# Attention output product split into three fp32r passes, with the turn of the probabilities ahead of the query products

### What is the reference?

```python
x = layer_norm(ctx, ln_m_g, ln_m_b)             # 64 rows of memory per sequence
lat = layer_norm(latents, ln_l_g, ln_l_b)       # 64 rows of latents per sequence
q = lat @ Wq                                    # 16 heads of 64
k, v = split(concatenate([x, lat], axis=1) @ Wkv)
dots = einsum('bhid,bhjd->bhij', q, k) * 64 ** -0.5
attn = softmax(dots, axis=-1)                   # over 128 keys
out = einsum('bhij,bhjd->bhid', attn, v)        # then heads merged
return out @ Wout
```

### What does the change do?

`a_O` becomes three fp32r matmuls: high part of the values times high part of the probabilities, low times high, high times low. ScalarE writes the high part of the turned probabilities (`pT_hi`) between the second and third of the four exponentials of unit s+2, and VectorE the low part (`pT_lo`, a subtraction) where it had the copy. GpSimd makes high and low parts of the values, one operation each per step, and adds the shift in place. On TensorE the four transposes `a_T` move from behind the query products `a_Q` to ahead of them. The second half of the expert weights is now loaded once all products `a_O` are done (before: all scores).

```diff
+        kvh, kvl = ([a.at(f"kv_{n}{j}", [P, AB, D], w3_at + 10 * P * E + 4096 * j + 2048 * i, F32R) for j in range(2)] for i, n in enumerate(("hi", "lo")))
...
-            sp.wait_ge(s_S, LAST)
+            sp.wait_ge(s_O, LAST)
             weights(1)
...
                     n, p2, u, there = unit(k, par, s)
                     if there:
-                        pe.wait_ge(s_ptc, n + 1)
+                        pe.wait_ge(s_ptl, n + 1)
                         at_least(pe, s_ol, n - 1)
-                        pe.matmul(psO[u % 2][:, :], kvtok[p2][:, u % AB, :], pt[u % 2][:, :], start=True, stop=True).then_inc(s_O, 1)
+                        if u == 0:
+                            pe.wait_ge(s_kvl, k + 1)
+                        kh, kl = kvh[p2][:, u % AB, :], kvl[p2][:, u % AB, :]
+                        for i, (l, r) in enumerate(((kh, pth), (kl, pth), (kh, ptl))):
+                            last = pe.matmul(psO[u % 2][:, :], l, r[u % 2][:, :], start=(i == 0), stop=(i == 2))
+                        last.then_inc(s_O, 1)
...
+                    n, p2, u, there = unit(k, par, s + 1)
+                    if there:
+                        pe.wait_ge(s_pn, n + 1)
+                        at_least(pe, s_ptl, n)
+                        for c in range(4):
+                            last = pe.transpose(psT[:, c * P:c * P + P], pn[u % 2][:, c, :], t["ident"][:, :])
+                        last.then_inc(s_T, 1)
+
                     n, p2, i, there = piece(k, par, s)
...
-                    n, p2, u, there = unit(k, par, s + 1)
-                    if there:
-                        pe.wait_ge(s_pn, n + 1)
-                        at_least(pe, s_ptc, n)
-                        for c in range(4):
-                            last = pe.transpose(psT[:, c * P:c * P + P], pn[u % 2][:, c, :], t["ident"][:, :])
-                        last.then_inc(s_T, 1)
                     if s == 0 and front:
-                        pe.wait_ge(s_kvtok, k + 2)
+                        pe.wait_ge(s_kvn, (AB + 2) * (k + 2))
...
-                            last = pe.transpose(psX[:, b * P:b * P + P], kvtok[1 - par][:, b, :], t["ident"][:, :])
+                            last = pe.transpose(psX[:, b * P:b * P + P], kvn[:, b, :], t["ident"][:, :])
...
-                        for c in range(4):
+                    for c in range(4):
+                        if c == 2 and unit(k, par, s + 1)[3]:
+                            act.wait_ge(s_T, k * UNITS + s + 2)
+                            at_least(act, s_O, k * UNITS + s)
+                            act.activation(pth[1 - u % 2][:, :], psT[:, :], ACT.Copy).then_inc(s_pth, 1)
+                        if there:
                             act.activation(pr[u % 2][:, c, :], psS[u % 2][:, c * P:c * P + P], ACT.Exp, bias=nmx[u % 2][:, c:c + 1],
                                            accum_out=sm[u % 2][:, c:c + 1]).then_inc(s_P, 1)
...
+                    if s == 1 and front:
+                        pl.wait_ge(s_kvn, (AB + 2) * (k + 2))
+                        at_least(pl, s_O, k * UNITS)
+                        pl.tensor_tensor(kvh[1 - par][:, :, :], kvn[:, :, :], t["one"][:, 0:1].rearrange("p (a b) -> p a b", b=1).broadcast_to([P, AB, D]), ALU.mult).then_inc(s_kvh, 1)
+                    if s == 2 and front:
+                        pl.wait_ge(s_kvh, k + 2)
+                        pl.tensor_tensor(kvl[1 - par][:, :, :], kvn[:, :, :], kvh[1 - par][:, :, :].bitcast(F32), ALU.subtract).then_inc(s_kvl, 1)
...
-                    pl.wait_ge(s_kvn, (AB + 1) * (k + 3))
-                    at_least(pl, s_O, (k + 1) * UNITS)
-                    pl.tensor_tensor(kvtok[par][:, :, :], kvn[:, :, :], t["shift"][:, :, :], ALU.add).then_inc(s_kvtok, 1)
+                    pl.wait_ge(s_kvn, (AB + 2) * (k + 3) - 1)
+                    pl.tensor_tensor(kvn[:, :, :], kvn[:, :, :], t["shift"][:, :, :], ALU.add).then_inc(s_kvn, 1)
...
-                        dve.wait_ge(s_T, n + 1)
+                        dve.wait_ge(s_pth, n + 1)
                         at_least(dve, s_O, n - 1)
-                        dve.tensor_copy(pt[u % 2][:, :], psT[:, :]).then_inc(s_ptc, 1)
+                        dve.tensor_tensor(ptl[u % 2][:, :], psT[:, :], pth[u % 2][:, :].bitcast(F32), ALU.subtract).then_inc(s_ptl, 1)
```

More of the change, by code:

```diff
@@ L602, in back_phase @@
         att = a.spot()
-        raw, kvn, kvtok, kvT, lath, latl, pr, pn, pt = (
+        raw, kvn, kvT, lath, latl, pr, pn, pth, ptl = (
             [a.sb(f"{n}{j}", shape, dt) for j in range(count)] for n, shape, dt, count in (
-                ("raw", [P, AB, D], F32, 2), ("kvn", [P, AB, D], F32, 1), ("kvtok", [P, AB, D], F32, 2), ("kvT", [P, AB * P], F32, 2),
+                ("raw", [P, AB, D], F32, 2), ("kvn", [P, AB, D], F32, 1), ("kvT", [P, AB * P], F32, 2),
                 ("lat_hi", [P, AT], F32R, 2), ("lat_lo", [P, AT], F32R, 2), ("probs", [P, 4, P], F32, 2), ("pnorm", [P, 4, P], F32, 2),
-                ("pT", [P, 4 * P], F32, 2)))
+                ("pT_hi", [P, 4 * P], F32R, 2), ("pT_lo", [P, 4 * P], F32R, 2)))
         kvn = kvn[0]
@@ L684, in back_phase @@
         s_c = [a.sem(f"a_c{j}") for j in range(2)]
[L685 to L688, removed]
+        (s_st, s_mv, s_ve, s_rs, s_kvn, s_kvh, s_kvl, s_kvp, s_kvT, s_lh, s_ll, s_qp, s_q, s_S, s_mx, s_P, s_rc, s_pn,
+         s_T, s_pth, s_ptl, s_O, s_oh, s_ol, s_Np, s_res, s_fp, s_h, s_fst, s_fmv, s_fve, s_frs, s_x2s, s_x2c) = (
+            a.sem("a_" + n) for n in ("st", "mv", "ve", "rs", "kvn", "kvh", "kvl", "kvp", "kvT", "lh", "ll", "qp", "q", "S", "mx",
+                                     "P", "rc", "pn", "T", "pth", "ptl", "O", "oh", "ol", "Np", "res", "fp", "h", "fst", "fmv", "fve", "frs", "x2s", "x2c"))
         (s_fill, s_const, s_rt, s_rh, s_rl, s_rlg, s_L, s_top, s_dif, s_hot, s_mk, s_ex, s_w, s_rk, s_cnt, s_lr, s_incl,
@@ L784, in _ @@
                 for par in range(2):
-                    sp.wait_ge(s_kvn, (i * 2 + (par - 1)) * (AB + 1))
+                    sp.wait_ge(s_kvn, (i * 2 + (par - 1)) * (AB + 2))
                     load(i * 2 + par, par)
-            sp.wait_ge(s_S, LAST)
+            sp.wait_ge(s_O, LAST)
             weights(1)
@@ L1014, in _ @@
             pe.wait_ge(s_res, AS)
-            pe.wait_ge(s_ptc, LAST)
+            pe.wait_ge(s_ptl, LAST)
             finish(psT)
@@ L1112, in step @@
                         act.wait_ge(s_rs, 2 * (k + 3))
-                        at_least(act, s_kvtok, k + 2)
+                        at_least(act, s_kvl, k + 2)
                         for b in range(2 * s - 8, 2 * s - 6):
@@ L1245, in around @@
                     pl.wait_ge(s_mv, AB * (k + 3))
-                    at_least(pl, s_kvn, (AB + 1) * (k + 2))
+                    at_least(pl, s_kvn, (AB + 2) * (k + 2))
                     pl.tensor_tensor(ve[:, :], mv[:, :, 1], t["eps"][:, 0:AB], ALU.add).then_inc(s_ve, 1)
@@ L1253, in around @@
                 if s == 6 and prep:
-                    pl.wait_ge(s_kvn, (AB + 1) * (k + 3) - 1)
+                    pl.wait_ge(s_kvn, (AB + 2) * (k + 3) - 2)
                     pl.tensor_tensor(kvn[:, :, :], kvn[:, :, :], t["gain"][:, :, :], ALU.mult).then_inc(s_kvn, 1)
@@ L1441, in step @@
                         dve.wait_ge(s_st, AB * (k + 3))
-                        at_least(dve, s_kvn, (AB + 1) * (k + 2))
+                        at_least(dve, s_kvn, (AB + 2) * (k + 2))
                     n, p2, u, there = unit(k, par, s + 2)
```

### What does the profiler show before the change?

How to read it: one execution, slowest core, us unless ns; L and a number is a source line. 1 busy time by engine, 2 the same in 40 slices (tenths; PEclk the granted TensorE clock), 3 DMA queues, 4 the chain that set the end, 5 groups by cost and what they waited for, 6 DMA issues and landing times.

```text
span 1108.4 us, 19786 instructions
## 1 busy us (share of the span) xinstructions
PE 922.6 (83%) x6045; PEld 770.2 (69%) x6047; DVE 726.3 (66%) x1780; ACT 592.0 (53%) x1741; POOL 530.5 (48%) x573
## 2 busy tenths in 40 slices
PE   4548888862899999999999989999889988987950
PEld 4325555541788888888888777788668988986850
DVE  2345787753366777677777877776777654676566
ACT  3434555420677777767776666666535544543310
POOL 0112222332344443344344477777717773777774
PEclk8778999976799999999999999999999998998995
DMA  5491000003100000000000001000324756872132
GB/s 157 153 404 47 14 9 1 1 0 111 42 11 11 10 12 2 8 9 9 10 10 11 1 28 35 23 25 30 109 82 134 222 175 171 222 195 77 53 96 62
DMA packets 88357, 77.06 MB, mean 70 GB/s; under 512 B 8640, under 2 KB 78944, under 8 KB 87392
## 3 DMA queue, kind: packets, MB, share of 16 engines
q1 hardware_dynamic: 80096, 59.43, 17.9%
q0 software_dynamic: 8192, 16.79, 5.1%
HBM read 38.44 MB, written 35.65 MB: 67 GB/s over the span
## 4 chain that ended last, share of the span: by engine, by line
PE 33%; POOL 18%; issue 10%; DVE 9%; ACT 4%; DMA 1%; another core or an unknown queue 0%; DVEq 0%; SPq 0%; POOLq 0%; ACTq 0%
POOL xs_rows L548 8%; PE a_Q L909 7%; PE a_O L886 6%; POOL got L554 6%; PE a_S L878 6%; PE a_N L857 4%; PE a_T L917 4%; POOL pnorm L1229 2%; PE a_T L972 2%; ACT probs L1086 2%; DVE sh L1519 1%; PE a_O L964 1%; DVE nmx L1447 1%; PE a_S L964 1%; DVE x2s L1429 1%
## 5 line engine op out<-in xcount | busy, mean ns | idle before, releaser
L1086 ACT ACTIVATE probs<-a_S,nmx 128x128 f32<-128x128 f32 x512 | 181.0, 366 | 148.7 <-DVE nmx L1447 148.4
L1229 POOL TENSOR_TENSOR pnorm<-probs,rec 128x512 f32<-128x512 f32 x128 | 133.0, 1039 | 225.9 <-DVE rec L1488 225.7
L909 PE MATMUL a_Q<-lat_hi,m_parts 128*128 128x256 f32 x512 | 148.4, 352 | 9.1 <-DVE lat_lo L1437 6.0
L554 POOL DMA_INDIRECT got<-y_rows,rows x128 | 128.2, 1002 | 55.4 <-issue 54.2
L548 POOL DMA_INDIRECT xs_rows<-xall,rows x128 | 125.7, 982 | 49.3 <-issue 49.3
L886 PE MATMUL a_O<-pT,kvtok 128*128 128x512 f32 x256 | 133.0, 601 | 12.3 <-DVE pT L1473 12.2
L878 PE MATMUL a_S<-kvT,qT 128*128 128x128 f32 x1024 | 136.3, 277 | 0.1
L1473 DVE COPY pT<-a_T 128x512 f32<-128x512 f32 x128 | 88.2, 689 | 61.0 <-PE a_T L917 60.2
L878 PEld LDWEIGHTS a_S<-kvT,qT 128*128 128x128 f32 x1024 | 126.9, 193 | 0.0
L857 PE MATMUL a_N<-oT_hi,n_parts 128*128 128x256 f32 x512 | 122.7, 303 | 1.1 <-DVE oT_lo L1453 1.0
L1447 DVE TENSOR_REDUCE nmx<-a_S 128x4 f32<-128x512 f32 x128 | 87.6, 684 | 55.0 <-PE a_S L878 54.4
(11 more groups left out here) (274 smaller groups left out, 2043.1 us busy)
## 6 DMA issues: line engine op xcount, KB each, us to landing
xs_rows<-zero_rows SPq DMA_DIRECT2D x24, 512.0 KB, 5.3
xj<-xs_rows SPq DMA_DIRECT2D x48, 256.0 KB, 3.0
y_rows<-yj SPq DMA_DIRECT2D x48, 256.0 KB
xin<-in_x_dram SPq DMA_DIRECT2D x8, 256.0 KB, 2.9
raw<-in_ctx_dram SPq DMA_DIRECT2D x32, 64.0 KB, 2.3
raw<-xall SPq DMA_DIRECT2D x32, 64.0 KB, 2.1
w<-in_L_ffn_gate_w_dram SPq DMA_DIRECT2D x2, 1024.0 KB, 6.6
w<-in_L_ffn_up_w_dram SPq DMA_DIRECT2D x2, 1024.0 KB, 9.7
```

The costliest lines, as they stand in the source:

```text
L554: pl.indirect_dma_start(got[:, i % GT * TOPK + k, :], None, y_rows[:, :], bass.IndirectOffsetOnAxis(ap=rows[:, k, i:i + 1], axis=0)).then_ ...
L909: last = pe.matmul(psQ[:, j * AT:j * AT + AT], l, r, start=(m == 0), stop=(m == 2))
L1086: act.activation(pr[u % 2][:, c, :], psS[u % 2][:, c * P:c * P + P], ACT.Exp, bias=nmx[u % 2][:, c:c + 1], accum_out=sm[u % 2][:, c:c + 1] ...
L1229: pl.tensor_tensor(pn[u % 2][:, :, :], pr[u % 2][:, :, :], rec[u % 2][:, :].rearrange("p (c o) -> p c o", o=1).broadcast_to([P, 4, P]), AL ...
```

### How fast was the old version?

| what | value |
|---|---|
| time, median of 3 runs (range) | 1109.84 us (1108.54 to 1110.27) |
| the profiled execution: its time / its span | 1110.25 us / 1108.4 us |
| PE, DVE, ACT, POOL busy over the span | 922.6, 726.3, 592.0, 530.5 us |
| first and last `a_O` matmul | 293.5 and 801.4 us |
| busy from 430 to 460 us: PE, DVE, ACT, POOL | 28.68, 21.51, 21.26, 11.95 us |
| same from 670 to 700 us | 28.14, 21.21, 20.95, 22.87 us |
| PE idle ahead of `a_O`, until DVE `pT` | 27.6 us in 31 waits |
| PE idle ahead of `a_T`, until POOL `pnorm` | 13.7 us in 23 waits |
| row maxima `nmx` on DVE, each | 684 ns |

### Faster or slower?

Change in run time: +2.7%.

The changed kernel takes 1139.55 us (median of 4 runs, 1137.31 to 1140.19) against 1109.19 us of the kernel before on the same chip: ratio 1.0269, 95% interval 1.0251 to 1.0287. It is slower by 30 us, four times the 7 us forecast, and above the range of 1097 to 1133 us. The profiled execution has a span of 1135.5 us (before: 1108.4), and its last `a_O` matmul starts at 829.9 us (before: 801.4): the loss is all in attention.

A forecast was written before the change was run, and what follows sets the result against it. TensorE was taken to bound attention (28.68 of 30 us busy); the 22 us saving is lost in the scores-to-turn loop and stalls add 5 to 8 us: likeliest 1116 us, 8 times in 10 between 1097 and 1133.

The forecast's parts named there:

- TensorE bounds the stage, and the product gets 0.17 us shorter: Attention, TensorE 28.68 of 30 us busy: three fp32r matmuls, 0.69 us, replace fp32's 0.86; 22 us saved if TensorE stays bound.
- The loop from scores to turn: Light units: scores to turn 5.4 us, turn to scores after next 1.87; 3.63 us a unit, so the saving is lost.
- The copy costs about 0.62 us: New ScalarE copy inside the exponentials: some 0.62 us per unit, raising ScalarE from 21.26 to about 26 of 30 us.
- Heavier units: Units where ScalarE normalizes or copies new keys, or VectorE routes: 0.3 to 0.5 us more stalls a step, 5 to 8 in all.
- GpSimd's two operations: Late steps: the new operations add some 2.6 us a step to GpSimd's 22.9 of 30 us.
- The strongest way to the other side: Attention: operand as early as before, shorter handovers, maxima ahead; two thirds of 22 us kept, 1095 us; chance of faster 0.31.

### Why was the prediction right in direction and wrong in size?

The main cause: the fp32r passes need a high part of the turned probabilities, and the ScalarE copy that makes it (597 ns) stands inside the loop from scores over maxima, exponentials, reciprocal and scaling to the transposes. Put by itself into the kernel that had only the turn moved, that copy made 1101.09 us into 1130.21, 29.1 us more; with the copy cut to 16 columns the changed kernel fell from 1139.55 to 1114.64 us. The second cause is GpSimd's high and low parts of the values in the late steps: cut there, they gave back 11.0 us.

- **TensorE bounds the stage, and the product gets 0.17 us shorter, 22 us over 128 units.** The size was right: 0.16 us, 20 us. It was to be kept only if TensorE stayed the bound, and in most units TensorE did not. In a steady step of eight units three kept it (3.62 to 3.47, 4.07 to 3.87, 4.06 to 3.89 us); in the others a stall ate it. Of the 20 us almost nothing reached the total: the fp32 kernel with the turn moved and the copy added took 1130.21 us, and the changed kernel with the parts of the values cut from step 10 on 1128.60, 1.6 us less, which is within the noise of the two (each is good to some 2 us). The Trainium skill, Perfetto Trace Analysis, section Optimization Strategy, advises to look for the gaps of the engine one optimizes and for the semaphore that ends them; in the trace of the changed kernel they stand ahead of the transposes, 109.2 us. Their sum alone misleads: the move by itself brought it from 13.7 to 60.8 us and made the kernel faster.
- **The loop from scores to turn takes about 7.3 us for two units with the copy in it, so a light unit stays at 3.63 us.** Right where the steps have no routing yet: in step 1 of the changed kernel two pairs of light units take 7.29 us (333.27 to 340.56) and 7.21 us (344.23 to 351.44), 7.24 before, and with the copy cut to 16 columns 6.92 and 6.90. In the steady steps it was not: the very unit that was read as light (sixth of the eight of its step) is the one in which VectorE picks the top experts ahead of the row maxima, and it went from 3.62 to 4.10 us, while the third unit, which has no such work, kept its saving.
- **The copy costs about 0.62 us.** Right, 597 ns. By the Trainium skill, ScalarE: Activation LUTs, section What ACT_TABLE_LOAD costs, an activation without pointer operands takes 186 ns and 0.833 ns a column: 612 ns for 512 columns and 199 for 16, as estimates; the traces have 597 and 183.
- **Heavier units add 0.3 to 0.5 us of stalls a step, 5 to 8 us in all.** This is the step that failed: the term was too small in the steady steps, and it left out the late ones. A steady step lost 0.86 us ((131.37 - 127.92) / 4), and that after keeping 0.5 us in three units: the other five grew by 1.4 us together, above all the one behind ScalarE's copy of the new keys (3.84 to 4.36), the one with the routing (3.62 to 4.12) and the one behind it (4.82 to 5.07). Four late steps lost 16.3 us (152.47 - 136.15), 4.1 each.
- **GpSimd's two operations add 2.6 us a late step.** They were named (1.04 and 1.28 us, so 2.3) but stood in the sum without a price. Cut from step 10 on, they gave back 11.0 us. GpSimd was not full, 22.45 us busy from 700 to 730; its queue was late in the fourth unit of a late step, where the scaling started 3.1 us after its reciprocal and TensorE stood idle for 2.41 us.
- **The strongest way to the other side: the move gives the product its operand early enough, 1095 us.** Half right. The move alone does help, 7.3 us, by shorter waits ahead of the product and the query products; the forecast had priced it only as an earlier need for the scaled probabilities. With the copy in place the earlier turn was still worth 5.6 us, since with the turn put back the changed kernel took 1145.19 us. No run with the whole copy in the loop came under 1128.6 us.

The account, from the 1108.43 us that the kernel before took beside the run with the turn moved alone: move -7.3, copy +29.1, GpSimd's parts +11.0, three passes for one fp32 (with the parts of the earlier steps) -1.6: 1139.6 us, where 1139.55 was measured. It comes out so because the last term is what is left, and each term is good to some 2 us; the kernel before took 1107.98 us beside the run with the copy added. That the terms add was tested once, with copy and parts both cut, at 1104.13 us where 1139.55 - 24.9 - 11.0 gives 1103.7.

Open stays whether a copy behind the fourth exponential, with the reciprocal ahead of the low part, would cost less; that was not tried.

### What carries over to other kernels?

Before you shorten the work of the busiest engine, follow the loop that comes back to it through the other engines, in a light unit and in the heaviest one, and put every operation that the change adds to it beside the slack: here 0.6 us a unit on an engine that was 71% busy cost 29 us, while 0.16 us less a unit on the engine that was 96% busy gave 1.6, no more than the noise. Look at what every engine does in the unit that you call light: here it was light for TensorE but the one in which VectorE picks the top experts. A sum of idle time ahead of one group is no price: the move raised it and paid. When a change has an order of work and a way of computing in it, try the order alone: here it was the only part that paid. Price additions to an in-order queue at the place where the queue is latest, not by its mean share.

### What did the runs show of the hardware?

The granted clock fell after two of three long waits of the late steps. Stretches of the changed kernel (us; busy and count of PE, PEld, DVE, ACT, POOL; granted clock; DMA share; GB/s):

```profile
672.90:675.40 2.50, 0.13 (x2) 0.03 (x1) 0.41 (x1) 0.66 (x4) 2.33 (x4) 1.00 0.09 30
675.40:679.70 4.30, 4.25 (x24) 4.26 (x25) 1.22 (x4) 3.03 (x9) 2.44 (x3) 0.61 0.04 15
679.70:684.00 4.30, 4.30 (x34) 4.00 (x33) 3.47 (x14) 3.25 (x13) 1.95 (x3) 0.99 0.09 31
...
714.03:717.07 3.04, 3.04 (x14) 3.04 (x15) 1.19 (x4) 1.89 (x7) 1.06 (x1) 0.50 0.06 22
...
748.00:754.40 6.40, 3.99 (x33) 3.77 (x32) 2.13 (x5) 3.33 (x14) 5.03 (x8) 1.00 0.09 30
```

After 2.4 us of idle TensorE (the transposes at 675.45 us waited 2.42 us) the granted clock of the next 4.3 us was 0.61, for most of it the lower level of 1.2 GHz, and then 0.99, the level of 2.4 GHz. One step later, after a wait of 2.41 us, it was 0.50 (1.2 GHz) from 714.03 to 717.07; the query matmuls there start 0.21 us apart (715.79 and 716.01), those of a light unit 0.12. Another step later the same wait of 2.41 us, ahead of the transposes at 752.51, left the clock at 1.00. So the same fourth unit took 7.90 us with the lower clock and 6.44 without, 1.5 us for one fall. With GpSimd's parts cut that unit took 5.4 us, and the granted clock from 660 to 800 us was 1.00: some of the 11.0 us are the clock's, by the units of 7.25 and 7.90 us against that of 6.44 an estimate of 2 us.
